# A four-layer graph network on one core: blocks of 125 nodes from a rotated start, and node work beside the gathers of the three sum passes

## What was changed

The nodes are cut into 50 blocks of 125, and no block is partial. Before the graph is built, a new part, turn_lists, picks the block border at which the edge list is to begin and reads the three lists from there out of copies that stand twice, one behind the other, in HBM. From that start, block k is complete at the latest by a unit that is known when the program is written (last_units). Nodes are numbered from there; a third list of rows keeps the old numbering for the first pass, which gathers from the input. The six parts of the three sum passes become three of sums_and_nodes: in one written-out loop over the units, each engine also does the stages of a block's node work at 1 to 5 units behind the block's last one. The gathers and their waits are as before. By-hand rows of ScalarE are issued 11 to a unit, and ScalarE stores the rows of the tables. The diff, cut to its core:

```diff
-        self.blocks = -(-nodes // P)
-        self.tail = nodes - (self.blocks - 1) * P
+        self.size = max(n for n in range(1, P + 1) if nodes % n == 0)
+        self.blocks = nodes // self.size
+        self.whole_tiles = edges // P
...
+def edge_pieces(g):
+
+    G, whole = g.groups, (g.groups - 1) * P * P
+    full, rest = (g.edges // P) % P, g.edges % P
+    return [(lambda t: t[:, 0:G - 1, :], 0, whole, lambda f: f.rearrange("(g r c) -> r g c", r=P, c=P)),
+            (lambda t: t[0:full, G - 1, :], whole, full * P, lambda f: f.rearrange("(r c) -> r c", c=P)),
+            (lambda t: t[full:full + 1, G - 1, 0:rest], whole + full * P, rest, lambda f: f.rearrange("(r c) -> r c", r=1))]
...
+                sp.wait_ge(K.twice_filled, 6 * 16)
+                sp.wait_ge(relisted, 1)
+                for twice, ordered in zip(K.twice, rows):
+                    for half in (0, g.edges):
+                        for part, start, count, shaped in edge_pieces(g):
+                            sp.dma_start(shaped(twice[half + start:half + start + count]), part(ordered)).then_inc(rewritten, 16)
+                sp.wait_ge(rewritten, 3 * 2 * 3 * 16)
...
+def turn_lists(nc, g, K):
+
+
+    G, NB, T = g.groups, g.blocks, g.whole_tiles
...
+            chained(nc.vector.tensor_copy(dst_f[:, :, :], rows[0][:, :, :]))
+            dve.wait_ge(numbered, 1)
+            nc.vector.tensor_scalar(score[:, :], number[:, :, 0], float(-T), None, ALU.mult)
+            chained(nc.vector.tensor_scalar(rows_f[:, 0, :], number[:, :, 0], float(g.size), None, ALU.mult))
+            chained(nc.vector.tensor_tensor(before[:, :, :], bcast(dst_f[:, :, P - 1], 1, NB),
+                                            rows_f[:, 0, :].unsqueeze(2).broadcast_to([P, NB, G]), ALU.is_lt))
+            nc.vector.tensor_reduce(tiles_before[:, :], before[:, :, :], AX.X, ALU.add).then_inc(tiles_counted, 1)
...
+            dve.wait_ge(totals, 1)
+            chained(nc.vector.scalar_tensor_tensor(score[:, :], K.bank[0][:, 0:NB], float(NB), score[:, :], ALU.mult, ALU.add))
+            chained(nc.vector.tensor_reduce(best[:, :], score[:, :], AX.X, ALU.max))
+            chained(nc.vector.tensor_scalar(score[:, :], score[:, :], best[:, :], None, ALU.is_ge))
+            chained(nc.vector.tensor_tensor(score[:, :], score[:, :], rows_f[:, 0, :], ALU.mult))
+            chained(nc.vector.tensor_reduce(K.base[:, :], score[:, :], AX.X, ALU.max))
+
+            chained(nc.vector.tensor_scalar(less[:, :, :], dst_f[:, :, :], K.base[:, :], None, ALU.is_lt))
+            nc.vector.tensor_reduce(less_sum[:, :], less.rearrange("p g c -> p (g c)"), AX.X, ALU.add).then_inc(less_counted, 1)
+
+            chained(nc.vector.tensor_scalar(rows_f[:, 0, :], rows_f[:, 0, :], K.base[:, :], None, ALU.add))
+            chained(nc.vector.tensor_scalar(rows_f[:, 1, :], rows_f[:, 0, :], float(g.nodes), float(g.nodes), ALU.is_ge, ALU.mult))
+            chained(nc.vector.tensor_tensor(K.first_row[:, :], rows_f[0:1, 0, :], rows_f[0:1, 1, :], ALU.subtract))
+            dve.wait_ge(edges_before, 1)
+            nc.vector.tensor_copy(first_edge[:, :], K.bank[1][0:1, 0:1]).then_inc(edge_known, 1)
...
+        def reload(eng, engine, lists):
+            eng.wait_ge(edge_known, 1)
+            eng.wait_ge(K.twice_filled, 6 * 16)
+            first = nc.values_load_multi_w_load_instructions(
+                first_edge[0:1, 0:1], engines=(engine,), min_val=0, max_val=g.edges,
+                skip_runtime_bounds_check_because="it counts edges")[1][0]
+            for a in lists:
+                for part, start, count, shaped in edge_pieces(g):
+                    eng.dma_start(part(rows[a]), shaped(K.twice[a][bass.ds(first + start, count)])).then_inc(reloaded, 16)
...
-        def load_nodes(eng, first, last):
-            with eng.Fori(first, last) as b:
-                eng.dma_start(K.x[:, bass.ds(b, 1), :].rearrange("p a d -> p (a d)"),
-                              x[bass.ds(b * P, P), :]).then_inc(K.x_loaded, 16)
+        def load_nodes(eng, engine, first, last):
+            for b in range(first, last):
+                if (b - first) % 5 == 0:
+                    row = nc.values_load_multi_w_load_instructions(
+                        K.first_row[0:1, b:b + 5], engines=(engine,), min_val=0, max_val=g.nodes - g.size,
+                        skip_runtime_bounds_check_because="blocks begin within the nodes")[1]
+                eng.dma_start(K.x[0:g.size, b, :], x[bass.ds(row[(b - first) % 5], g.size), :]).then_inc(K.x_loaded, 16)
...
+            nc.vector.tensor_scalar(wraps[:, 0, :], flat(dst_f), K.base[:, :], float(g.nodes), ALU.is_lt, ALU.mult)
+            chained(nc.vector.tensor_scalar(wraps[:, 1, :], own_f.rearrange("p g c -> p (g c)"), K.base[:, :], float(g.nodes),
+                                            ALU.is_lt, ALU.mult))
+            nc.vector.scalar_tensor_tensor(flat(dst_f), flat(dst_f), K.base[:, :], wraps[:, 0, :], ALU.subtract, ALU.add)
+            chained(nc.vector.scalar_tensor_tensor(flat(src_f), own_f.rearrange("p g c -> p (g c)"), K.base[:, :],
+                                                   wraps[:, 1, :], ALU.subtract, ALU.add))
...
+            for into, rows in zip(row_bytes, (src_f, rel_f, own_f)):
...
+        @block.scalar
+        def _(act):
+            for twice, n in zip(K.twice, ("dst", "src", "edge_type_8")):
+                for start in (0, g.edges):
+                    act.dma_start(twice[start:start + g.edges].rearrange("(a b) -> a b", a=g.size),
+                                  W[n].rearrange("(a b) -> a b", a=g.size)).then_inc(K.twice_filled, 16)
...
+def last_units(g):
+
+
+    ends = [(k * P * g.whole_tiles + (2 * P - 3) * g.blocks) // (P * g.blocks) + k - 1 for k in range(1, g.blocks + 1)]
+    return [min(g.units - 1, e // UNIT) for e in ends]
+
+
+def due(ready, n, lag):
+
+    return [k for k, u in enumerate(ready) if u + lag == n]
+
+
+class RowsOfEngine:
+
+
+    def __init__(self, g, rows, eng, engine, tiles, per_unit):
+        self.g, self.rows, self.eng, self.engine, self.per_unit = g, rows, eng, engine, per_unit
+        self.waiting = [(T, r) for T in tiles for r in range(P)]
+
+    def at_unit(self, v):
+        for _ in range(self.per_unit):
+            if self.waiting and (self.waiting[0][0] - BY_ROW * ROW_SLOTS + self.g.blocks) // UNIT + 3 <= v:
+                self.rows.bring(self.eng, self.engine, *self.waiting.pop(0))
...
+def sums_and_nodes(nc, g, K, kind, name, table, index, row_list, out, affine=None):
+
+    with ExitStack() as ctx:
+        M = Memory(nc, ctx, K, name)
+        N, NB, B = g.units, g.blocks, g.size
+        ready = last_units(g)
+        gin, last_one = kind == GIN, kind == LAST
...
+            def members(n):
+                reach(dve, summed, n + 1 - RING)
+                member(nc, K, Step(n // RING, n % RING, RING)).then_inc(member_ready, 1)
+
+            registers = {}
+
+            def add(n, k):
+                if k == 0:
+                    registers[0] = block_numbers(nc, mybir.EngineType.DVE, K, g, Step(n, 0, 1))
+                    dve.wait_ge(summed, n + 1)
+                reach(dve, added, n * UNIT + k)
+                into = at_block(K.acc, registers[0][k], D)
+                nc.vector.tensor_tensor(into, into, banks[n % 2][:, k * P:(k + 1) * P], ALU.add).then_inc(added, 1)
+
+            def enter(k):
+                dve.wait_ge(added, (ready[k] + 1) * UNIT)
+                if gin:
+                    reach(dve, turned, k)
+                    nc.vector.scalar_tensor_tensor(z_in[:, :], x(k), K.eta1[:, :], acc(k), ALU.mult, ALU.add).then_inc(input_ready, 1)
+                    return
+                nc.vector.tensor_tensor(joined[:, :], acc(k), own(k), ALU.add).then_inc(input_ready, 1)
+                if not last_one:
+                    dve.wait_ge(input_ready, k + 1)
+                    reach(dve, row_turned, k)
+                    nc.vector.scalar_tensor_tensor(z_in[:, :], joined[:, :], 0.0, K.rel_b1[:, :], ALU.max, ALU.add).then_inc(row_ready, 1)
+
+            def count_out(k, j, src, sem, upto):
+                dve.wait_ge(sem, upto)
+                nc.vector.bn_stats(stats[:, j, :], src).then_inc(counted[j], 1)
+                dve.wait_ge(counted[j], 2 * k + 1)
+                reach(dve, rooted[j], k)
+                nc.vector.bn_aggr(moments[:, j, :], stats[:, j, :]).then_inc(counted[j], 1)
+
+            def normalize(k, j, into, src):
+                dve.wait_ge(rooted[j], k + 1)
+                nc.vector.reciprocal(scale[:, j, :], root[:, j, :]).then_inc(normed[j], 1)
+                dve.wait_ge(normed[j], (2 if j == 0 else 1) * k + 1)
+                return nc.vector.tensor_scalar(into, src, moments[:, j, 0:1], scale[:, j, :], ALU.subtract, ALU.mult)
+
+            def join(k):
+                normalize(k, 0, norm[:, :], layer[:, :]).then_inc(normed[0], 1)
+                dve.wait_ge(normed[0], 2 * k + 2)
```

(191 more changed lines are left out.)

123 lines of the change are left out of this document (104 added, 19 removed).

## What the kernel has to compute

```python
edge_index = jnp.stack([src, dst])
x = _layernorm(x + _L0_gnn_ref(x, ...))   # sum over edges of sigmoid(q.k) * v, times Wo, x added, layer norm
x = _layernorm(x + _L1_gnn_ref(x, ...))   # GAT: 4 heads, softmax over the edges into a node
# layer 2 (GIN)
sum_hu = jax.ops.segment_sum(node_features[src], dst, num_segments=N)
z = (1.0 + eta) * node_features + sum_hu
h = jax.nn.relu(z @ W1.T + b1)
h = jax.nn.relu(h @ W2.T + b2)
x = _layernorm(x + _layer_norm(h, ln_gamma, ln_beta) + node_features)
# layer 3, two relational layers over 8 edge types
def _rgcn_layer(h, src, dst, et, W, SW, b, activate, residual):
    xw = jnp.einsum('nc,rco->rno', h, W)
    msg = xw[et, src]
    agg = jax.ops.segment_sum(msg, dst, num_segments=N)
    out = h @ SW + agg
    if residual:
        out = out + h
    if activate:
        out = jax.nn.relu(out)
    return out + b
h = _rgcn_layer(x, src, dst, edge_type, w1, sw1, b1, activate=True, residual=True)
h = _rgcn_layer(h, src, dst, edge_type, w2, sw2, b2, activate=False, residual=False)
x = _layernorm(x + h)
```

## Baseline

| | before |
|---|---|
| measured time, median of 3 (lowest to highest) | 6193.31 us (6189.03 to 6194.15) |
| profiled execution, its own time | 6185.05 us |
| its span | 6183.2 us |
| granted TensorE clock, mean | 0.605 |
| TensorE, VectorE, ScalarE, GpSimd busy | 51%, 53%, 20%, 68% |
| DMA | 358.50 MB, 58 GB/s |

### Its profile

One profiled execution on the slowest core, in us unless ns is written; L12 is line 12 of the kernel. 1 busy time (PEld: TensorE's weight loads), 2 busy tenths in 40 slices (PEclk: granted clock), 3 DMA queues, 4 the chain that ended last, 5 costly groups with the idle time before them and its releaser, 6 DMA issues. The chain is left out here.

```text
span 6183.2 us, 115373 instructions
## 1 busy us (share of the span) xinstructions
PE 3168.1 (51%) x16357; PEld 2621.3 (42%) x16358; DVE 3280.4 (53%) x10402; ACT 1261.4 (20%) x4830; POOL 4174.2 (68%) x4611
## 2 busy tenths in 40 slices
PE   4666666774555555124444449544444484444441
PEld 3665656534544544113333335333333343333331
DVE  5666666646777777753333337433333343333335
ACT  1444444434545545200000005100000020000000
POOL 3777777547777777257777773677777617777772
PEclk8778788656555655555555558655555585555555
DMA  2222222112222222112222223222222242222221
GB/s 65 53 54 53 54 54 54 34 28 56 56 56 56 56 56 56 29 47 54 55 55 54 54 53 126 87 54 54 54 54 55 58 167 55 54 54 54 54 53 41
DMA packets 233567, 358.50 MB, mean 58 GB/s; under 512 B 109905, under 2 KB 153956, under 8 KB 233060
## 3 DMA queue, kind: packets, MB, share of 16 engines
q0 software_dynamic: 131584, 273.35, 17.6%
q1 hardware_dynamic: 85484, 75.38, 3.6%
q10 hardware_dynamic: 15992, 4.80, 0.4%
HBM read 291.07 MB, written 62.12 MB: 57 GB/s over the span
## 5 line engine op out<-in xcount | busy, mean ns | idle before, releaser
L1082 PE MATMUL bank<-ring,member 128*128 x5280 | 1350.7, 436 | 1921.6 <-SPq L805 1310.7
L1082 PEld LDWEIGHTS bank<-ring,member 128*128 128x128 f32 x5280 | 1162.3, 324 | 2109.6 <-issue 2109.6
L825 POOL DMA_INDIRECT ring<-rel_table,rel_tile x1608 | 1546.9, 962 | 649.6 <-issue 453.4
L1027 DVE TENSOR_TENSOR acc<-acc,bank 128x128 f32 x2640 | 757.8, 287 | 1833.3 <-PE bank L1082 1523.0
L1172 POOL DMA_INDIRECT ring<-soft_table,src_row x880 | 854.9, 971 | 282.1 <-issue 264.5
L825 POOL DMA_INDIRECT ring<-in_x,src_tile x820 | 793.3, 967 | 254.2 <-issue 246.9
L825 POOL DMA_INDIRECT ring<-gin_table,src_tile x804 | 775.1, 964 | 250.3 <-issue 227.2
L1298 PE MATMUL bank<-ring,member 128*128 128x132 f32 x1760 | 422.9, 425 | 180.6 <-DVE ring L1401 139.5
L858 DVE TENSOR_TENSOR member<-col,node 128x512 f32<-128x512 f32 x660 | 456.5, 692 | 47.0 <-issue 46.3
L1298 PEld LDWEIGHTS bank<-ring,member 128*128 128x128 f32 x1760 | 387.2, 324 | 196.7 <-DVE ring L1401 164.0
L988 PE MATMUL bank<-own,attn_member_t 128*128 x1760 | 325.5, 342 | 261.7 <-SPq L805 231.4
(11 more groups left out here) (270 smaller groups left out, 4366.6 us busy)
## 6 DMA issues: line engine op xcount, KB each, us to landing
ring<-rel_table ACTq DMA_DIRECT2D x4096, 0.5 KB
ring<-rel_table SPq DMA_DIRECT2D x3072, 0.5 KB
ring<-gin_table ACTq DMA_DIRECT2D x2048, 0.5 KB
ring<-rel_table,rel_tile POOLq DMA_INDIRECT x1608
rel_table<-gin_nodes_rows SPq DMA_DIRECT2D x49, 512.0 KB, 2.6
rel_table<-rel_nodes_rows SPq DMA_DIRECT2D x49, 512.0 KB, 2.6
ring<-in_x SPq DMA_DIRECT2D x1536, 0.5 KB
ring<-gin_table SPq DMA_DIRECT2D x1536, 0.5 KB
```

The costliest lines, as they stand in the source:

```text
L825: pool.indirect_dma_start(out=K.ring[:, tile_slot(at), 0:D], out_offset=None, in_=table, in_offset=bass.IndirectOffsetOnAxis(ap=index[:, a ...
L1027: nc.vector.tensor_tensor(into, into, banks[u.s % 2][:, k * P:(k + 1) * P], ALU.add).then_inc(added, 1)
L1082: last = nc.tensor.matmul(banks[u.s % 2][:, k * P:(k + 1) * P], K.member[:, u.s, k, :], at_slot(K, slot[k], D), start=True, stop=True)
```

## Timing with the edit

The kernel now needs 0.51% more time.

The changed kernel takes 6222.15 us (median of 5, 6217.41 to 6224.12) against 6189.51 us before: 1.0051 times as long, 95% interval 1.0036 to 1.0065. It is a little slower, where a gain of 312 us was forecast.

The account below looks back on a forecast made before the run. The prediction took GpSimd's gathers to pace the sum passes, with 429 us of node work between them on the path. From 6193 us it took 362 off and added 50, giving 5881 us; likeliest 5880, range 5815 to 5955.

Parts of the forecast that it names:

- a gain of 312 us: Whole kernel: 362 us gained by putting node work beside the gathers, less 50 us added, from 6193 to 5881 us.
- GpSimd sets the pace of the sum passes: Sum passes: GpSimd issues a gather about every 1.27 us, 804 gathers in 1020 us, while other engines are less busy.
- the time between them: Between sum passes and after the last: GpSimd idle 187, 146 and 96 us for node work, 429 us on the path.
- The node work fits in the idle time of the other engines: Joined passes: node stages on VectorE, TensorE and ScalarE fit beside the gathers, gaining 429 - 67 = 362 us.
- the ends of the passes: After each pass's gathers: last unit's sum, last block's chain, its store and the barrier remain, 30, 22 and 15 us.
- The node stages hold VectorE for 145 us, and TensorE for 168 us: Node work after the first pass: VectorE 145 us, TensorE 168 at clock 0.93, nearer 300 at 0.51; ScalarE 101.
- the strongest way to the other side: Joined passes: in-order node work delays sums and by-hand copies, GpSimd waits for slots; 330 us lost, 6210 us; slower 0.05.
- The preparation, 50 us in all: Added time: 30 us to turn the lists ahead of the passes, 20 us for 50 blocks and less gather lead.
- the lists and the node loads: Ahead of the passes: some 20 chained operations, three DMA rounds, a barrier, a third list and node loads, 30 us.
- the shorter lead and the 50th block: 50 blocks instead of 49 lengthen two node passes by 2%, and gathers run one unit less ahead: 20 us.

## Looking back

### Why the prediction was wrong

The forecast was 5880 us (5815 to 5955), faster at 0.94. Measured were 6222 us, 0.5% slower than before.

**The main cause: the joined GIN pass is paced by a chain of engines that each work in a fixed order, not by its gathers.** TensorE, VectorE and ScalarE are busy for 0.53, 0.44 and 0.09 of it, but each does a block's node stages and its part of the next sums in one order, and most stages are handed over within the same unit, so they wait for each other in turn. The pass with its node work took 1324 us, where its two parts took 1207 before, and GpSimd waited 214.1 us for ring slots. Three edits each took a part of that chain away. With VectorE's copy of a block's new rows and ScalarE's copy and store of them one unit later, the kernel took 6119 us, 103 less, all of it in this pass (1218 us). With no rows brought by hand on ScalarE it took 6131 us, 92 less. With each store of 125 rows cut into 112 and 13 it took 6155 us, 68 less. With all three (and TensorE's sums ahead of its node stages) it took 5941 us, 281 less and 4% faster than before, and the gathers set the pace again.

Point by point:

- *GpSimd sets the pace of the sum passes, and the time between them lies on the path (429 us).* This held for the kernel before. With the three edits it set the pace of the joined passes again, at 1066 to 1073 us each for 820 gathers.
- *The node work fits in the idle time of the other engines, so that only 30, 22 and 15 us are left at the ends of the passes; gain 362 us.* This is the step that failed. Sums of busy time said that the work fits, and it does; they say nothing of the order in which it can be done. The three passes together took 3488.7 us against 3486.8 before, so the gain was 0, 362 us short: 274 in the GIN pass (1324 for 1050), 78 in the second (1120 for 1042) and 9 in the last (1044 for 1035). The last pass, whose node work never touches TensorE, came out nearly as forecast. The ends themselves were sized well: with the three edits they were 30, 19 and 13 us.
- *The node stages hold VectorE for 145 us, and TensorE for 168 us, nearer 300 at the lower clock.* TensorE's estimate was right: beside 410 us of sums it was busy for 289 us in the GIN pass. VectorE's left out what it took over from GpSimd (67 us in the node pass before): it was busy for 584 us, where the two parts before held it for 542.
- *Rows by hand on ScalarE.* They had no term in the sum and were named only in the strongest way to the other side. ScalarE issues 11 to a unit, 3.5 to 6 us, ahead of its next node copy; in the block that was followed through the trace, the copy of a transposed block waited 5.75 us behind them. The 92 us that the kernel gained without them are net: GpSimd had 20 us more to do in each pass. In the second pass, which fell from 1120 to 1073 us, they were the largest part of the loss.
- *The store of the new rows.* Its slower transfer had no term at all. A block of 125 rows is stored far more slowly than one of 128: with the blocks of 125 and the passes apart, the kernel took 6424 us, and 6246 with each such store cut into 112 and 13 rows. In the joined passes the same cut took 68 us off. ScalarE's issues were no shorter with it; by what path the slow stores delayed the joined passes is not shown.
- *The preparation, 50 us in all.* This was near: with the passes apart and the stores cut, the kernel took 56 us more than before. 30 us were given to the lists and the node loads, and in the changed kernel the first GIN gather came 37 us later (27 of them ahead of the first pass, 10 by longer passes and node work before GIN). 20 us were given to the shorter lead and the 50th block, and the three passes apart took 19 us more: some 7 in the gathers, whose waits for ring slots rose from 18.0 to 23.2 us in the GIN pass, and 12 in the node work.
- *The other side: half a microsecond more in each of the 660 units takes the gain back, 6210 us.* Its first half, node work in order that delays sums and copies, was the mechanism that came. Its second half, waits for slots early and late by the shorter lead, was not: 191.2 of the 214.1 us of slot waits lie between 2800 and 3800 us, in the middle of the GIN pass. Over the three passes 362 / 660 = 0.55 us a unit were lost, and in the GIN pass 1.2. That the time came within 12 us is luck in part, since the half microsecond was not worked out from a row and no term stood for the store. It was given 0.05 only, because the slack was read from busy shares. What could have shown it is in the change itself: VectorE's copy waits for three products of TensorE made in the same unit, and stands ahead of the additions that TensorE's next sums need. The records of the wide ones took 1.1 us each at the granted clock of 0.62 (0.6 us in the apart pass, at 0.93).

The three parts explain the loss together. The lower clock of the joined pass is not a fourth: with the three edits it was 0.65 in the GIN pass, and the gathers set the pace all the same. Nor does the sum of a wait tell its price: VectorE's wait for the three products, over the same 1000 us, was 179.6 us in the changed kernel, 47.7 with the later copy alone, and 190.7 with all edits, where it cost nothing. Moving TensorE's sums ahead of its node stages did nothing by itself (6230 us); whether it adds something beside the others was not tried apart.

### What to carry to other kernels

Before work is moved beside a paced loop, write down for each engine the order of one iteration and follow a block through it: a handover within the same iteration can put the iterations of both engines end to end, as here, and a busy share of 0.5 does not help. Give a stage that waits for long products an iteration of distance, and keep long runs of DMA issues off an engine whose small copies others wait for. When a tile's row count changes, look at the transfers of such tiles before anything else.

### What the runs showed of the hardware

The store of 125 rows of 4 KB from SBUF went out every 4.6 us in a pass that waited for it, and the one of 128 rows every 2.6 us; cut into 112 and 13 rows, the pair went every 2.7 us, two issues notwithstanding. The pass moved 104 GB/s with whole stores and 172 with cut ones.

The Trainium skill, in "DMA: Bandwidth & Descriptors", section "Why a DMA increments its semaphore by 16 and not by 1", says that a copy is spread over the largest number of engines, up to 16, that divides the slowest dimension of both sides. By that rule, as an estimate, 125 rows go over 5 engines, 112 over 16 and 13 over 13. The traces agree: with each store of 128 rows came 16 small packets, with each of 125 rows 5, and with each pair of 112 and 13 rows 29, and the 16 DMA engines were busy for 0.44, 0.29 and 0.56 of that pass on average, where 5 of 16 is 0.31.

A second thing: 11 one-row issues on ScalarE's queue take 3.5 us, but 6.0 us and more about every third time, with whole stores and cut ones alike. The kernel loads the next 32 row numbers into registers once in 32 issues. In the changed kernel's trace the issue behind such a load starts 2.65 us after the one before it, and any other 0.32 us (medians within groups of 11), and no group with a load inside took less than 5.88 us.
